# Linear attention in a decoder layer: four sets of q, k, v and y buffers instead of two

## The diff under test

The phase keeps four sets of q, k, v and y (`SLOTS = QUADS`, which is 4), each with its own semaphores, and loops over four rounds of four quads instead of eight rounds of two. The four first loads are issued at the start; from then on the queue waits for the y of a quad, stores it and loads the quad four further on into the same set. Tiles, matmuls and the number and size of the DMAs are the same.

```diff
-    PAIRS = NQ // 2
+    SLOTS = QUADS
+    ROUNDS = NQ // SLOTS
...
-        q = [ph.sb(f"q{i}", [STACK1, 4, T], BF16) for i in range(2)]
-        k = [ph.sb(f"k{i}", [STACK1, 4, T], BF16) for i in range(2)]
-        v = [ph.sb(f"v{i}", [P, BLOCKS, VW]) for i in range(2)]
+        q = [ph.sb(f"q{i}", [STACK1, 4, T], BF16) for i in range(SLOTS)]
+        k = [ph.sb(f"k{i}", [STACK1, 4, T], BF16) for i in range(SLOTS)]
+        v = [ph.sb(f"v{i}", [P, BLOCKS, VW]) for i in range(SLOTS)]
...
-        y = ph.sb("y", [P, 2, T])
+        y = ph.sb("y", [P, SLOTS, T])
...
-            def pair(kk, more):
-                for pr in range(2):
+            def around(kk, more):
+                for pr in range(SLOTS):
 
                     sp.wait_ge(y_done[pr], kk * BLOCKS + BLOCKS + START)
-                    sp.dma_start(io["y"][bass.ds(kk * (2 * P) + pr * P, P)], y[:, pr]).then_inc(stored[pr], 16)
+                    sp.dma_start(io["y"][bass.ds(kk * (SLOTS * P) + pr * P, P)], y[:, pr]).then_inc(stored[pr], 16)
                     if more:
                         load(kk + 1, pr)
 
-            for pr in range(2):
+            for pr in range(SLOTS):
                 load(0, pr)
-            with sp.Fori(0, PAIRS - 1) as kk:
-                pair(kk, True)
-            pair(PAIRS - 1, False)
...
+            with sp.Fori(0, ROUNDS - 1) as kk:
+                around(kk, True)
+            around(ROUNDS - 1, False)
...
             features(0, 0, 0)
-            with pe.Fori(0, PAIRS - 1) as kk:
-                quad(kk, 0, (kk, 1))
-                quad(kk, 1, (kk + 1, 0))
-            quad(PAIRS - 1, 0, (PAIRS - 1, 1))
-            quad(PAIRS - 1, 1, None)
+            with pe.Fori(0, ROUNDS - 1) as kk:
+                for pr in range(SLOTS):
+                    quad(kk, pr, (kk, pr + 1) if pr + 1 < SLOTS else (kk + 1, 0))
+            for pr in range(SLOTS):
+                quad(ROUNDS - 1, pr, (ROUNDS - 1, pr + 1) if pr + 1 < SLOTS else None)
```

More of the change, by code:

```diff
@@ L407, in linear_attention @@
         consts_in, cleared = ph.sem("consts_in"), ph.sem("cleared")
-        landed = ph.sems("landed", 2)
+        landed = ph.sems("landed", SLOTS)
         kT_ps, qT_ps, k_ps, att_ps, y_ps, stateT_ps, state_ps = (
@@ L412, in linear_attention @@
             ph.sem(n) for n in ("kT_done", "qT_done", "k_done", "att_done", "stateT_done", "state_done"))
-        y_done = ph.sems("y_done", 2)
-        stored = ph.sems("stored", 2)
+        y_done = ph.sems("y_done", SLOTS)
+        stored = ph.sems("stored", SLOTS)
         LOADS = 9
@@ L418, in step @@
         def step(kk, pr, c):
-            return kk * (2 * BLOCKS) + pr * BLOCKS + c
+            return kk * (SLOTS * BLOCKS) + pr * BLOCKS + c
         def state_step(kk, pr, c):
-            return kk * (2 * (BLOCKS - 1)) + pr * (BLOCKS - 1) + c
+            return kk * (SLOTS * (BLOCKS - 1)) + pr * (BLOCKS - 1) + c
         blk = ph.block()
@@ L437, in load @@
             def load(kk, pr):
-                heads = bass.ds(kk * 8 + pr * 4, 4)
+                heads = bass.ds(kk * HEADS + pr * 4, 4)
                 for side, (dst, stored_parts) in enumerate(((q[pr], io["q_parts"]), (k[pr], io["k_parts"]))):
-                    load_stack(sp, dst, stored_parts, kk * 2 + pr, LEFT, landed[pr])
+                    load_stack(sp, dst, stored_parts, kk * SLOTS + pr, LEFT, landed[pr])
                     sp.dma_start(dst[STACK:STACK1], io["norms"].rearrange("n (h s) t -> n h s t", s=2)[:, heads, side]).then_inc(landed[pr], 16)
-                sp.dma_start(v[pr][:, :, :], io["v"][bass.ds(kk * (2 * T) + pr * T, T)]
+                sp.dma_start(v[pr][:, :, :], io["v"][bass.ds(kk * (SLOTS * T) + pr * T, T)]
                              .rearrange("(n p) w -> p n w", p=P)).then_inc(landed[pr], 16)
-            def pair(kk, more):
-                for pr in range(2):
+            def around(kk, more):
+                for pr in range(SLOTS):
                     sp.wait_ge(y_done[pr], kk * BLOCKS + BLOCKS + START)
-                    sp.dma_start(io["y"][bass.ds(kk * (2 * P) + pr * P, P)], y[:, pr]).then_inc(stored[pr], 16)
+                    sp.dma_start(io["y"][bass.ds(kk * (SLOTS * P) + pr * P, P)], y[:, pr]).then_inc(stored[pr], 16)
                     if more:
                         load(kk + 1, pr)
-            for pr in range(2):
+            for pr in range(SLOTS):
                 load(0, pr)
-            with sp.Fori(0, PAIRS - 1) as kk:
-                pair(kk, True)
-            pair(PAIRS - 1, False)
-            for pr in range(2):
-                sp.wait_ge(stored[pr], PAIRS * 16 + START)
+            with sp.Fori(0, ROUNDS - 1) as kk:
+                around(kk, True)
+            around(ROUNDS - 1, False)
+            for pr in range(SLOTS):
+                sp.wait_ge(stored[pr], ROUNDS * 16 + START)
         @blk.tensor
@@ L512, in quad @@
                     else:
-                        pe.wait_ge(y_done[1 - pr], kk * BLOCKS + pr * BLOCKS + START)
+                        pe.wait_ge(y_done[(pr - 1) % SLOTS], kk * BLOCKS + (pr > 0) * BLOCKS + START)
                     pe.wait_ge(att_done, step(kk, pr, c) + 1 + START)
@@ L554, in _ @@
             exp_k(0, 0, 0)
[L555 to L559, removed]
+            with act.Fori(0, ROUNDS - 1) as kk:
+                for pr in range(SLOTS):
+                    quad(kk, pr, (kk, pr + 1) if pr + 1 < SLOTS else (kk + 1, 0))
+            for pr in range(SLOTS):
+                quad(ROUNDS - 1, pr, (ROUNDS - 1, pr + 1) if pr + 1 < SLOTS else None)
         @blk.vector
@@ L568, in _ @@
             dve.wait_ge(consts_in, 16 * N_CONST + START)
-            with dve.Fori(0, PAIRS) as kk:
-                for pr in range(2):
+            with dve.Fori(0, ROUNDS) as kk:
+                for pr in range(SLOTS):
                     dve.wait_ge(stored[pr], kk * 16 + START)
```

## The computation

```python
def _phi(x, omega):
    m = omega.shape[1]
    proj = jnp.einsum('bhtd,dm->bhtm', x, omega)
    norm_sq_half = 0.5 * jnp.sum(x * x, axis=-1, keepdims=True)
    return jnp.exp(proj - norm_sq_half) / math.sqrt(m)
...
phi_q = _phi(q, omega)
phi_k = _phi(k, omega)
kv = phi_k[..., :, None] * v[..., None, :]
S = jnp.cumsum(kv, axis=2)
Z = jnp.cumsum(phi_k, axis=2)
num = jnp.einsum('bhtm,bhtmd->bhtd', phi_q, S)
den = jnp.einsum('bhtm,bhtm->bht', phi_q, Z)[..., None] + EPS
y = num / den
```

## The kernel as it stood

| | before |
|---|---|
| measured time, median of two | 2396.19 us |
| span of the profiled execution | 2399.3 us |
| PE (matmul) busy | 1917.5 us, 80% |
| DVE busy | 1504.8 us, 63% |
| ACT busy | 901.3 us, 38% |
| DMA, main queue, share of 16 engines | 24.4% |
| first and last feature matmul of linear attention (L472) | 162.0 and 659.5 us |
| TensorE idle before L472 for a load of v | 168.1 us |

### One profiled run, no edit

The page is one execution under the profiler, slowest core; times in us unless marked ns, Lnnn a source line. Parts: engine busy times, 40 slices in busy tenths (PEclk is TensorE's granted clock), DMA queues, the critical chain, the costliest instruction groups (busy, mean ns, idle before and its releaser), DMA issues. The chain is left out here.

```text
span 2399.3 us, 41683 instructions
## 1 busy us (share of the span) xinstructions
PE 1917.5 (80%) x14336; PEld 1274.2 (53%) x14336; DVE 1504.8 (63%) x3145; ACT 901.3 (38%) x1382; POOL 299.4 (12%) x372
## 2 busy tenths in 40 slices
PE   7928666777738824898999999975639999999998
PEld 4626555555525512343434444423328888888887
DVE  7914333333349855686777888815377777777776
ACT  5514333334303300565655666650122232232322
POOL 2100000000014200111111111114344000000000
PEclk9969888888869965899999999997869999999999
DMA  6932222222147732022112122016551000000000
GB/s 178 216 85 78 75 76 72 68 81 77 54 135 213 212 102 84 23 73 65 60 58 79 54 66 69 19 35 192 170 136 43 28 29 28 2 28 28 19 10 9
DMA packets 181108, 187.47 MB, mean 78 GB/s; under 512 B 95952, under 2 KB 152160, under 8 KB 174816
## 3 DMA queue, kind: packets, MB, share of 16 engines
q1 hardware_dynamic: 165488, 171.64, 24.4%
q10 hardware_dynamic: 15472, 13.84, 2.3%
HBM read 114.60 MB, written 70.46 MB: 77 GB/s over the span
## 5 line engine op out<-in xcount | busy, mean ns | idle before, releaser
L1368 DVE TENSOR_REDUCE sa_piece_max<-sa_ps_m 128x1 f32<-128x512 f32 (+4 forms) x1024 | 486.6, 531 | 182.1 <-PE sa_ps_m L1210 121.6
L1325 ACT ACTIVATE sa_prob<-sa_ps_s 128x1024 f32<-128x1024 f32 (+3 forms) x480 | 374.8, 825 | 366.8 <-PE sa_ps_s L1237 214.9
L1205 PE MATMUL sa_ps_m<-sa_k,sa_q 96*128 96x358 bf16 (+7 forms) x1024 | 268.5, 303 | 5.3 <-DVE sa_piece_max L1368 2.2
L1701 DVE SCALAR_TENSOR_TENSOR mo_acc<-mo_ps_o,mo_comb,mo_acc 128x256 f32<-128x256 f32 x512 | 212.3, 477 | 80.9 <-PE mo_ps_o L149 80.9
L536 ACT ACTIVATE la_phi_kT<-la_ps_kT 128x512 f32<-128x512 f32 x128 | 76.5, 597 | 351.6 <-PE la_ps_kT L472 351.6
L1578 ACT ACTIVATE mo_h_hi<-mo_h 128x512 fp32r<-128x512 f32 x144 | 91.0, 632 | 260.0 <-DVE mo_h L1682 260.0
L472 PE MATMUL la_ps_kT<-la_k,la_omega 99*128 99x512 bf16 x128 | 54.2, 423 | 168.1 <-DMA la_v<-s_v 168.1
L1344 POOL TENSOR_SCALAR_AFFINE_SELECT sa_prob<-sa_prob 128x256 f32<-128x256 f32 x256 | 102.9, 408 | 672.7 <-ACT sa_prob L1325 670.2
L1237 PE MATMUL sa_ps_s<-sa_q,sa_k 99*128 99x512 bf16 (+3 forms) x768 | 180.4, 330 | 2.1 <-ACT sa_prob L1325 2.0
L1203 PE MATMUL sa_ps_m<-sa_km,sa_q 96*128 96x154 bf16 x512 | 124.8, 246 | 65.1 <-DMA sa_vm<-mem 47.3
L576 DVE TENSOR_TENSOR la_att<-la_ps_att,la_cap 128x512 f32<-128x512 f32 x128 | 88.6, 692 | 137.5 <-PE la_ps_att L491 137.5
(11 more groups left out here) (189 smaller groups left out, 3885.1 us busy)
## 6 DMA issues: line engine op xcount, KB each, us to landing
s_y<-la_y SPq DMA_DIRECT2D x16, 512.0 KB, 2.7
s_x<-cl_xn SPq DMA_DIRECT2D x16, 512.0 KB, 5.5
s_y<-sa_y SPq DMA_DIRECT2D x16, 512.0 KB, 2.6
mo_w<-experts SPq DMA_DIRECT2D x18, 384.0 KB
s_q_parts<-pj_parts SPq DMA_DIRECT2D x16, 384.0 KB, 4.1
s_k_parts<-pj_parts SPq DMA_DIRECT2D x16, 384.0 KB, 2.6
la_q<-s_q_parts SPq DMA_DIRECT2D x16, 384.0 KB
la_k<-s_k_parts SPq DMA_DIRECT2D x16, 384.0 KB
```

Source lines behind the costliest of these rows:

```text
L1205: last = nc.tensor.matmul(ps_m[:, s, a - lo:hi - lo], qs, k[g][0:STACK, j, a - MEM:hi - MEM], start=lo > 0, stop=True, skip_group_check=True)
L1325: nc.scalar.activation(dst, src, ACT.Exp, scale=HD ** -0.5).then_inc(expd[s], 1)
L1368: nc.vector.tensor_reduce(piece_max[:, j, t, n:n + 1], ps_m[:, s, 0:hi - lo], AX.X, ALU.max).then_inc(piece_done[s], 1)
L1701: last = nc.vector.scalar_tensor_tensor(acc[:, t], ps_o[:, i % 2, t], comb[:, half, t, i - 1:i], acc[:, t], ALU.mult, ALU.add)
```

## Expected

Transfers on two DMA engines were taken to bound the linear attention stage. Removing 5.4 us over fourteen cycles gives 76 us, or 95 us at 25.6 us a quad; taking 81 us, 2396 - 81 = 2315 us, range 2292 to 2337.

## Measured

Run time went down by 4.1%.

With four sets the kernel takes 2298.95 us, the median of two runs (2296.47 and 2301.43), against 2396.19 us before: a ratio of 0.9585 with a 95% interval of 0.9565 to 0.9605, 97 us less. The profiled execution after took 2301.43 us, its span is 2299.7 us.

The account below looks back on a forecast made before the run.

Parts of the forecast that it names:

- The main cause: Linear attention, between loads: with two buffers the DMA queue empties; four sets remove that gap, 5.4 us a quad.
- a few DMA engines bound the stage: Linear attention loads: a DMA share of 0.12 to 0.13 of sixteen means two engines carry them, 25.6 us a load.
- transfer would still exceed compute: Linear attention after the change: 27 us of transfer a quad still exceeds 21.2 us of compute, so some waiting remains.
- The sum: Linear attention, fourteen cycles: 5.4 us off each, 76 us, or 95 us at 25.6 us a quad; 81 us taken.
- The wait per quad: TensorE at quad starts: 168.1 us in fifteen waits, 11.2 us each, leaving about 21.2 us of compute a quad.
- Three loads waiting in the queue: Linear attention's DMA queue: with four sets of buffers, three loads always wait in it.
- The way to the other side: Stores and loads issued in order get no closer: period 32 us, about 2396 us; chance 0.07 for within 2%.

## Looking back

### Why the prediction was right, and where its sizes were off

**The main cause.** The gain is that the DMA queue no longer runs empty between two loads. With the new loop, its four y buffers and its code, but two sets of q, k and v, the kernel took 2400.59 us, the time of before (ratio 1.0013, 1.0001 to 1.0025). The four sets of q, k and v make all of the 97 us: with them quads come every 25.2 us instead of 32.4 us, and from 184 to 188 us, where the DMA share was 0.00 before, it is 0.35.

**That a few DMA engines bound the stage: right.** The prediction read a DMA share of 0.12 to 0.13 as two of sixteen engines and took these two as what sets the pace. With the repeated parts of q and k loaded copy by copy, so that all engines carry them, and with only two sets, TensorE waited for no load but the first, a quad took 21.7 us, and the kernel 2239.25 us (ratio 0.9331, 0.9316 to 0.9347). With four sets on top it took 2256.13 us. Four sets are worth 97 us with the loads as they were and nothing with the loads spread, where the longer loop that comes with them costs 17 us: they only kept a few busy engines at work.

The Trainium skill says why the engines are few, on the page "DMA: Bandwidth & Descriptors", in the section "Rules for kernel authors": the outermost dimension sets the number of engines, and a leading broadcast of c copies confines a DMA to at most c of them. The trace agrees: the repeated parts have 3 and 2 copies, and in the first load, after its first 8 us, the share is 0.18 to 0.19, three of sixteen, and then 0.13, two of sixteen. The windows are of the kernel after:

```profile
140.00:144.00 4.00, 0.00 (x0) 0.00 (x0) 0.00 (x0) 0.00 (x0) 0.00 (x0) 0.50 0.19 54
144.00:148.00 4.00, 0.00 (x0) 0.00 (x0) 0.00 (x0) 0.00 (x0) 0.00 (x0) 0.50 0.18 77
...
152.00:156.00 4.00, 0.00 (x0) 0.00 (x0) 0.00 (x0) 0.00 (x0) 0.00 (x0) 0.50 0.13 53
```

The last number but one of a row is the DMA share.

**That transfer would still exceed compute: right.** The queue was expected to go on setting the pace, and it does: landings come every 25.2 us, and a quad that never waits takes 21.7 us. Storing each y twice lengthened the quad to 25.65 us and the kernel to 2310.87 us, which a stage bound by compute would not have shown.

**The sum: the load was sized too long.** The prediction took 25.6 us for a load, half of the time from the first issue until two loads had drained (183.9 - 132.26 = 51.6 us, so 25.8 us by its own numbers), and 1 to 2 us for a store, an estimate without a row behind it, 27 us together. After the change a load took 23.6 us where no store was in its way, and a load with its store 25.2 us. The 25.6 us held the start of the first load, which takes 29.7 us from issue to use; the start belongs in the sum once, and the steps between landings are the better measure. One such step would not have been enough either: before the change the second load had drained about 22 us after the first was in use (162.0 to 184 us), and 22 us with 1 to 2 us for a store would have promised some 120 to 130 us. In the run with each y stored twice, loads with no store before them took 24.9 us. Only the steady pace of 25.2 us, seen after the change, carries the sum. Fourteen quads at 32.4 - 25.2 = 7.2 us give 101 us where the prediction had 76 us at 27 us a quad. The stage in fact ended 105 us earlier, the kernel 97 us, against a forecast of 81 us: 2298.95 us where 2315 us was named, within 2292 to 2337. That the kernel came closer to the forecast than the stage is luck: in this pair of traces the phases behind took 5 to 8 us longer, which nobody forecast.

**The wait per quad: misread, without effect on the sum.** The prediction divided 168.1 us of waiting by fifteen, 11.2 us each, and had 21.2 us of compute left. One of the fifteen waits is the first load's, 42.6 us. The other fourteen average 9.0 us, so a quad took 23.4 us beside its wait. That is more than the 21.7 us of a quad that never waits: in each pause the granted clock fell to 0.50, the lower of its two levels (1.2 GHz), and the first matmuls behind it ran at that clock. A feature matmul took 634 ns there and 381 ns otherwise. With the pauses short, TensorE's granted clock over the stage rose from 0.83 to 0.91, and its busy time fell by 16.5 us.

**Three loads waiting in the queue: not so.** The prediction had three loads waiting at all times. Four buffers were free, but the issuing queue stood 17 to 20 us in the first DMAs of a load, or in a store. The second load's first three DMAs were through only at 137.65 + 20.04 = 157.7 us, about 4 us before the first load was in use at 162.07 us, so the queue held little more than the load being carried. The trace before showed the same at its start, where the second load stood 20.11 us. It was enough, as the pace shows. Whether three sets would do as well was not tried.

**The way to the other side.** The prediction named stores and loads that, issued in order behind a full queue, get no closer together. The queue was full and the order the same, but it didn't matter: the next load's first DMAs were in the queue before the load ahead had landed, and the landings came every 25.2 us.

### What to carry to other kernels

When an engine waits for loads, read the share of the DMA engines while it waits: here 0.13 meant two engines at work and fourteen idle, and more buffers then hid only the gaps between loads, 97 us, while loads whose outermost dimension spreads over all engines took the wait away, about 160 us with two buffers. Size a queue that never empties by several steps between landings, with the stores in it, not by the time of the first loads, which holds their start: the steps here were 22 to 25 us without stores and 25.2 us with them. And take the first wait of a stage out of a sum of waits before dividing it.

### What the runs showed of the hardware that was not expected

- A loop body of four quads costs time that one of two quads doesn't: TensorE stood 5.23 and 4.81 us at the two jumps back (3.37 and 5.16 us with the loads spread), where no "issue" pause of its matmuls exceeded 0.2 us before. The instruction queue moved 2.11 MB instead of 1.54 MB. The same loop with two sets and the loads as they were paused 2.81 and 3.04 us at its jumps and moved 2.10 MB, so this comes with the loop and not with the buffers. That the code of the longer body is fetched anew is the likely reason, but only argued. With the loads as they were, the pauses hide behind the transfers; with the loads spread they are most of 17 us.
- The same bytes kept sixteen engines busier than three, by the profile's share, which counts the time of packets. Over the stage the DMA share was 0.24 at 73 GB/s before and 0.69 at 105 GB/s with the loads spread: 73 / (0.24 x 16) = 19 GB/s for a busy engine against 105 / (0.69 x 16) = 9.5 GB/s. Spreading shortened a load by less than the number of engines says; why an engine moved less in its busy time is not shown.
- A store that took 0.4 us to issue took 16 to 17 us every second time when the queue was full, and held up the loads issued behind it; landings kept coming every 25.2 us.
